# A graph network on one core: the GCN layers collect a slot's four steps in one PSUM bank and add it once, with the degree scale moved behind the sum

## The chip, the cores and the metric

One core of a Trainium2 chip. The metric is the device time of one execution in microseconds (us). The kernel before took 8188.31 us (median of 3 runs, 8181.11 to 8188.47).

## The reference, cut to what matters

There are 50000 nodes of 128 features and 25000 edges, sorted by target. The program runs three GraphSAGE layers, three GCN layers, an MLP over edge aggregates and one attention layer. The change touches the GCN layers and what feeds them:

```python
src, dst, norm = _gcn_norm(edge_index, n)        # self loops added; norm = dinv[src] * dinv[dst]
residual = x @ Wr + br
def _gcn_layer(x, W, b, src, dst, norm, n):
    h = x @ W
    msg = h[src] * norm[:, None]
    out = jax.ops.segment_sum(msg, dst, num_segments=n)
    return out + b
h = jax.nn.relu(_gcn_layer(h, W0, b0, ...)) + residual
h = jax.nn.relu(_gcn_layer(h, W1, b1, ...))
h = jax.nn.relu(_gcn_layer(h, W2, b2, ...))
```

## The kernel before, in words

Nodes lie in 98 blocks (`NB`) of 512; a block is four tiles of 128 nodes (`SUB` = 4), held as 128 x 512 numbers. Edges lie in 196 chunks (`NC`) of 128. Both lists are ordered by node, so the program walks them together: 588 *steps* (`NT`), each one pair of chunk and tile, and four steps make one of 147 *slots* (`SLOTS`). Which chunk and which tile a step has depends on the data, so `plan` works it out on the chip and writes it to a table of integers, `tabs`. Engines read their places out of it into registers while they run.

Each of the six layers (`sage0` to `sage2`, `gcn0` to `gcn2`, all by `conv_layer`) is one sweep over the slots. For slot s:

- GpSimd gathers the chunks' source rows from the table `T` into a ring `G` (one indirect DMA a chunk, 64 KB).
- SyncE's queue loads a one-hot matrix `OH` (256 KB, ring of 4), prefills a ring `AG` of 56 blocks with the nodes' own term from `S` (256 KB, first 98 slots only: `prefill`), loads what else the layer needs, and stores what it makes. It is one queue in program order: a wait of one transfer holds all behind it.
- TensorE (`work`) reads four places and a count of gathers needed (`need`) from `tabs`, waits for the add of slot s-2, multiplies each step's one-hot with its gathered rows into a quarter of the bank `psS[s % 2]` (fp32, each matmul two records in the trace), and in the first 51 slots issues three filler matmuls ahead.
- VectorE (`add`) reads four places, and adds each quarter of the bank, times a weight (`WS`), to its tile in `AG`: four dependent operations, L1466, each waiting for the one before.

A block is complete 51 slots after its number (`OPEN` = 51). From there each slot also carries one block through the epilogue: TensorE transposes (`turn`, L1412), in `gcn0` it also multiplies the residual (`project`, psR), then the next layer's matrix (`multiply`, psO, L1431); ScalarE empties the banks (`evacuate`; `take` writes `To`, and `So` = the same times `dinv2`); SyncE stores `To` into the next `T` and `So` into the next `S` (`store_next`). `To` and `So` are rings of two, so `take` of block b waits until the stores of block b-2 have landed. In `gcn1` VectorE makes `So` out of `To` (`take_bias`, L1535). `sage2` and `gcn2` join the layer with the stream `X` and normalise it (`join`, `stats`, `root`, `invert`, `apply`); `sage2` then goes on to transposes, psO, `To` and `So` for `gcn0`; `gcn2` stores `Hn`.

So a layer has three stretches: the *first* (slots 0 to 50, no epilogue), the *middle* (slots 51 to 97, epilogue and prefills) and the *last* (slots 98 to 146, epilogue without prefills).

The waits are written as counts: `it.wait(pe, added, SUB, -SUB)` is "all adds up to slot s-2".

## Time and profile before

| | us |
|---|---|
| median of 3 runs | 8188.31 |
| the profiled execution, its own time | 8168.03 |
| its span, first to last instruction | 8166.3 |
| `sage2`, first to last matmul into psS | about 2750 to 3473 |
| `gcn0` to `gcn2`, first to last matmul into psS | 3532.7 to 5198.0 |

Share of the span busy: TensorE 74%, VectorE 63%, GpSimd 44%, ScalarE 38%. These are averages over stages with different limits. Times in the timeline are from the start of the span; a row gives start, duration, engine, line, operation, tiles, count, and in brackets how long the engine had been idle and on whom the wait is put down. In tables of windows the clock is the granted TensorE clock as a share of 2.4 GHz, and the DMA share is the mean busy share of the 16 DMA engines.

### The profile page before, as it was taken

The numbers are of one execution on the slowest core, as the hardware profiler recorded it, in microseconds if no ns is written. First come the engines' busy times: TensorE is split into PE (matmuls) and PEld (weight loads), VectorE is DVE, ScalarE is ACT, GpSimd is POOL, SyncE is SP. The second block draws the span as 40 slices with busy tenths as digits, with TensorE's granted clock in tenths as the row PEclk, the third lists the DMA queues.
The fourth block names the chain that finished last, engine by engine and source line by source line (L and its number), as shares of the span: only waits on it lengthen the run. The fifth ranks groups of instructions, "written<-read, shape, count | busy, mean of one in ns | idle before, by whom it ended". The sixth has DMA issues, their size and how long they took to land. (4 is left out here: it accounts for less than half of the span.)

```text
span 8166.3 us, 156189 instructions
## 1 busy us (share of the span) xinstructions
PE 6020.0 (74%) x31021; PEld 4238.6 (52%) x31118; DVE 5142.1 (63%) x17972; ACT 3086.1 (38%) x7991; POOL 3575.4 (44%) x3847
## 2 busy tenths in 40 slices
PE   6769977687979766667766744599999962334998
PEld 1334423566857645545656543488887632223554
DVE  7968779787757666644456667444444335555998
ACT  1522215442513157725614334323232420002887
POOL 1633316354343322142243332245454027776999
PEclk9989969899999988889999965699999975555999
DMA  5033310488788788778777787566665972222554
GB/s 207 1 130 122 119 74 1 167 295 265 264 269 280 240 290 287 256 246 292 247 254 249 249 284 250 189 193 188 192 188 170 328 263 59 60 59 81 164 166 136
DMA packets 885583, 1587.16 MB, mean 194 GB/s; under 512 B 128087, under 2 KB 234482, under 8 KB 884104
## 3 DMA queue, kind: packets, MB, share of 16 engines
q1 hardware_dynamic: 608358, 1158.24, 42.0%
q0 software_dynamic: 109888, 241.89, 11.2%
q10 hardware_dynamic: 167010, 182.94, 6.3%
q8 instruction: 172, 2.82, 0.2%
q14 instruction: 155, 1.27, 0.1%
HBM read 890.73 MB, written 694.61 MB: 194 GB/s over the span
## 5 line engine op out<-in xcount | busy, mean ns | idle before, releaser
L1297 POOL DMA_INDIRECT gcn_G<-T,by_dstother x588 | 559.7, 952 | 1180.6 <-PE gcn_psS L1399 757.9
L1297 POOL DMA_INDIRECT sage_G<-T,by_dstother x588 | 579.1, 985 | 1074.0 <-PE sage_psS L1399 757.0
L1466 DVE SCALAR_TENSOR_TENSOR gcn_AG<-gcn_psS,WS_dinv,gcn_AG 128x128 f32 x1764 | 618.3, 350 | 467.3 <-DVE gcn_AG L1466 248.2
L1466 DVE SCALAR_TENSOR_TENSOR sage_AG<-sage_psS,WS_inv,sage_AG 128x128 f32 x1764 | 617.9, 350 | 462.9 <-DVE sage_AG L1466 220.4
L1399 PE MATMUL gcn_psS<-gcn_G,gcn_OH 128*128 x3528 | 593.1, 321 | 379.2 <-DVE gcn_AG L1466 339.8
L1399 PEld LDWEIGHTS gcn_psS<-gcn_G,gcn_OH 128*128 128x128 f32 x3528 | 529.2, 225 | 464.8 <-issue 443.4
L881 PE MATMUL e_psS<-e_msg,e_same 128*128 128x136 f32 x392 | 156.3, 502 | 585.9 <-issue 430.8
L1755 ACT ACTIVATE mlp_HT<-mlp_psH,m_b 128x512 f32<-128x512 f32 x392 | 269.4, 687 | 772.5 <-PE mlp_psH L1704 772.5
L1399 PEld LDWEIGHTS sage_psS<-sage_G,sage_OH 128*128 128x128 f32 x3528 | 462.7, 196 | 128.5 <-issue 96.9
L1399 PE MATMUL sage_psS<-sage_G,sage_OH 128*128 x3528 | 489.6, 283 | 32.3 <-POOLq L1290 19.4
L1704 PEld LDWEIGHTS mlp_psH<-ident,mlp_R 128*128 128x128 f32 x3136 | 412.8, 192 | 188.3 <-issue 188.3
L1679 POOL DMA_INDIRECT mlp_R<-PRE,ridx x392 | 421.1, 1074 | 192.7 <-issue 110.0
L1737 DVE TENSOR_TENSOR mlp_X<-mlp_psO,mlp_X 128x512 f32<-128x512 f32 x98 | 67.7, 691 | 601.6 <-PE mlp_psO L1715 601.6
L881 PEld LDWEIGHTS e_psS<-e_msg,e_same 128*128 128x128 f32 x392 | 98.2, 311 | 644.3 <-issue 635.9
L1704 PE MATMUL mlp_psH<-ident,mlp_R 128*128 128x128 f32 x3136 | 414.1, 275 | 0.0
L1226 PE MATMUL sage_psO<-s_w,sage_hT 128*128 128x256 f32 x1568 | 380.9, 386 | 41.4 <-ACT sage_So L1623 24.9
L1701 PE MATMUL mlp_psH<-mlp_hT,m_w 128*128 128x512 f32 x784 | 403.0, 596 | 3.9 <-DMA mlp_R<-PRE,ridx 3.9
L778 POOL DMA_INDIRECT e_G<-KV,by_dstother x196 | 192.9, 984 | 413.6 <-SPq L769 348.7
L1715 PE MATMUL mlp_psO<-m_w,mlp_HT 128*128 128x128 f32 x3136 | 366.0, 275 | 0.0
L1616 ACT ACTIVATE gcn_To<-gcn_psO,dinv 128x128 f32<-128x128 f32 x784 | 223.8, 370 | 374.0 <-DMA T<-gcn_To 131.3
L1715 PEld LDWEIGHTS mlp_psO<-m_w,mlp_HT 128*128 128x128 f32 x3136 | 358.0, 192 | 0.0
L922 POOL DMA_INDIRECT pre_G<-in_edge_attr_dram,by_srcother x196 | 202.0, 1031 | 328.7 <-PE pre_psT L989 279.1
(375 smaller groups left out, 15351.8 us busy)
## 6 DMA issues: line engine op xcount, KB each, us to landing
gcn_OH<-OH SPq DMA_DIRECT2D x441, 256.0 KB
sage_AG<-S SPq DMA_DIRECT2D x294, 256.0 KB
T<-sage_To SPq DMA_DIRECT2D x294, 256.0 KB
S<-sage_So SPq DMA_DIRECT2D x294, 256.0 KB
sage_OH<-OH SPq DMA_DIRECT2D x294, 256.0 KB
gcn_AG<-S SPq DMA_DIRECT2D x294, 256.0 KB
PRE<-pre_rows SPq DMA_DIRECT2D x49, 1024.0 KB
T<-gcn_To SPq DMA_DIRECT2D x196, 256.0 KB
```

The costliest lines, as they stand in the source:

```text
L881: ins = nc.tensor.matmul(psS[s][0:EC, 0:W], same[:, s, :], values, start=True, stop=first)
L922: pool.indirect_dma_start(out=G[g % 2][:, m, :], out_offset=None, in_=table, in_offset=bass.IndirectOffsetOnAxis(ap=t["other"][:, c:c + 1] ...
L1226: last = nc.tensor.matmul(psO[2 * s + m // 2][:, m % 2 * 2 * D:(m % 2 + 1) * 2 * D], hT[:, s, m * P:(m + 1) * P], w, start=True, stop=True)
L1297: pool.indirect_dma_start(out=G[:, c % RG * D:(c % RG + 1) * D], out_offset=None, in_=T_in[:, :], in_offset=bass.IndirectOffsetOnAxis(ap=b ...
L1399: last = nc.tensor.matmul(psS[s][:, m * P:(m + 1) * P], OH[:, it.mod(4), m * P:(m + 1) * P], G[:, bass.ds(at[m], D)], start=True, stop=True)
L1466: nc.vector.scalar_tensor_tensor(here, psS[s][:, m * P:(m + 1) * P], WS[:, bass.ds(it.lin(SUB, m), 1)], here, ALU.mult, ALU.add)\
L1616: last = nc.scalar.activation(To[:, s, m, :], psO[s][:, m * P:(m + 1) * P], ACT.Copy, scale=k["dinv"][:, bass.ds(it.lin(SUB, m), 1)])
L1679: pool.indirect_dma_start(out=R[:, s % RL, m, :], out_offset=None, in_=pre, in_offset=bass.IndirectOffsetOnAxis(ap=k["ridx"][:, c:c + 1], ...
L1701: nc.tensor.matmul(psH[g][:, :], k["m_w1"][:, 0, g * P:(g + 1) * P], hT[:, u % 2, :], start=True, stop=True)
L1704: last = nc.tensor.matmul(psH[g][:, m * P:(m + 1) * P], R[:, u % RL, m, g * P:(g + 1) * P], k["ident"][:, :], start=False, stop=True, skip ...
L1715: last = nc.tensor.matmul(psO[s][:, m * P:(m + 1) * P], HT[:, s, g, m * P:(m + 1) * P], k["m_w2"][:, g, :], start=g == 0, stop=g == HG - 1)
L1755: nc.scalar.activation(HT[:, u % 2, g, :], psH[g][:, :], ACT.Relu, bias=k["m_b1"][:, g:g + 1]).then_inc(relud1, 1)
```

## The change

`conv_layer` stays for the three SAGE layers; the GCN layers move to a new function `conv_slots`.

- **One bank, one add.** `plan` makes a second set of places: for each step, its tile's distance from the slot's first tile. TensorE first writes zeros over the whole bank with one bf16 matmul (`zb`, 512 columns), then adds each step's product at its distance (the output address comes from a register). VectorE reads one place and adds all 512 columns to `AG` in one operation. `AG` has one block more (`pad`), which is folded back once (`fold`).
- **The scale behind the sum.** The weight of a GCN edge is `dinv[dst]`, the same for all of a tile's row, so it is applied once a block: VectorE `scale` (128 x 512) in `gcn0` and `gcn1`, and ScalarE `scale_row` (four operations of 128 x 128, in place of one `relu_row` of 128 x 512) in `gcn2`. This is one stage more, so the epilogue starts a slot later.
- **No `S` for `gcn0` and `gcn1`.** The own term is then the same row as in `T`, so `sage2` and `gcn0` make and store no `So` (four ScalarE operations and one 256 KB store a block each) and the prefill of `gcn0` and `gcn1` reads `T`. `gcn1` still makes `So`, by a formula with the new table `root`.
- **TensorE's registers.** The eight places (four chunks, four distances) lie side by side in `tabs` and come with one load; the load of `need` moves behind the zeroing matmul and the fillers (of which two are left beside it).

```diff
-                nc.vector.tensor_tensor(k["dinv2"][:, :], k["dinv"][:, :], k["dinv"][:, :], ALU.mult)
+                nc.vector.tensor_tensor(k["root"][:, :], k["dinv"][:, :], more[:, :], ALU.mult)
...
+                places = lambda x: tabs[32:33, :].rearrange("p (s x k) -> p s x k", x=2, k=SUB)[:, :, x, :]
+                ch.link(nc.vector.tensor_scalar(places(1), slots(wrap[32:33, :]), float(D), None, ALU.mult))
...
# sage2's store_next (conv_layer)
                     store_rows(sp, T_out, To[:, it.mod(2), :, :], it, st[it.mod(2)])
-                    it.wait(sp, outS, 1, 1)
-                    store_rows(sp, S_out, So[:, it.mod(2), :, :], it, ss[it.mod(2)])
+                    if inner:
+                        it.wait(sp, outS, 1, 1)
+                        store_rows(sp, S_out, So[:, it.mod(2), :, :], it, ss[it.mod(2)])
...
# conv_slots, TensorE
+                def work(it):
+                    _, places = nc.values_load_multi_w_load_instructions(
+                        tabs[32:33, bass.ds(it.lin(2 * SUB), 2 * SUB)], ...)
+                    at = places[0:SUB]
+                    to = [nc.s_assert_within(x, 0, (SUB - 1) * P, ...) for x in places[SUB:2 * SUB]]
+                    it.wait(pe, added, 1, -1)
+                    nc.tensor.matmul(psS[s][:, :], k["zb"][:, 0:P], k["zb"][:, :], start=True, stop=True)
+                    if it.first < OPEN:
+                        for _ in range(2):
+                            nc.tensor.matmul(psS[s][:, :], k["filler"][:, 0:P], k["zb"][:, :], start=False, ...)
+                    need = pe.value_load(tabs[64:65, bass.ds(it.lin(), 1)], min_val=1, max_val=NC)
+                    it.wait_ring(pe, oh)
+                    pe.wait_ge(arrived, need)
+                    for m in range(SUB):
+                        here = psS[s][:, bass.ds(to[m], P)] if m else psS[s][:, 0:P]
+                        last = nc.tensor.matmul(here, OH[:, it.mod(4), m * P:(m + 1) * P], G[:, bass.ds(at[m], D)],
+                                                start=False, stop=True, skip_group_check=True)
...
# conv_slots, VectorE
+                def add(it):
+                    at = dve.value_load(tabs[0:1, bass.ds(it.lin(SUB), 1)], min_val=0, max_val=RB * SUB * D - D)
+                    it.wait(dve, done, 1, 1)
+                    here = AG[:, bass.ds(at, BLK)]
+                    nc.vector.tensor_tensor(here, here, psS[s][:, :], ALU.add).then_inc(added, 1)
+                def scale(it):
+                    complete(dve, it)
+                    it.wait(dve, turned, 1, -1)
+                    nc.vector.tensor_tensor(A[:, s, :, :], ring(it).rearrange("p (k d) -> p k d", k=SUB),
+                                            weight[:, bass.ds(it.lin(SUB), SUB)].unsqueeze(2)
+                                            .broadcast_to([P, SUB, D]), ALU.mult).then_inc(scaled, 1)
...
# conv_slots, ScalarE (gcn2)
+                def scale_row(it):
+                    complete(act, it)
+                    it.wait(act, joined, 1, -1)
+                    for m in range(SUB):
+                        last = nc.scalar.activation(Z[:, s, m, :], ring_tile(it, m), ACT.Relu,
+                                                    scale=weight[:, bass.ds(it.lin(SUB, m), 1)])
...
-        conv_layer(nc, k, "gcn0", by_dst, "gcn", T[1], S[1], dinv, bias=k["g_b"][:, 0:1], w_next=g_w(1),
-                   T_out=T[0], S_out=S[0], w_res=g_w(3), res_bias=k["g_b"][:, 2:3], gT_in=GT)
+        conv_slots(nc, k, "gcn0", by_dst, T[1], T[1], dinv, bias=k["g_b"][:, 0:1], w_next=g_w(1), T_out=T[0],
+                   w_res=g_w(3), res_bias=k["g_b"][:, 2:3], gT_in=GT)
```

What stands in a row on TensorE in the middle of `gcn0`, from one slot's psO to its next psO. `tabs` is the table of places, an `ISA` row sets addresses from registers. Before:

```order
L1431 MATMUL gcn_psO<-g_w,gcn_hT 128x128 x4
L1384 TENSOR_LOAD tabs
L1387 TENSOR_LOAD tabs
L1387 ISA x2
L1399 ISA
L1399 MATMUL gcn_psS<-gcn_G,gcn_OH 128x128
...
L1412 MATMUL gcn_psT<-ident,gcn_AG 128x128 x4
L1419 MATMUL gcn_psR<-gcn_gT,g_w 128x512
```

And now:

```order
L1753 MATMUL gcn_psO<-g_w,gcn_hT 128x128 x4
L1708 TENSOR_LOAD tabs
L1716 MATMUL gcn_psS<-zb 128x512
L1721 TENSOR_LOAD tabs
L1721 ISA x2
L1726 ISA
L1726 MATMUL gcn_psS<-gcn_G,gcn_OH 128x128
...
L1735 MATMUL gcn_psT<-ident,gcn_A 128x128 x4
L1743 MATMUL gcn_psR<-gcn_gT,g_w 128x512
```

There are two loads in both; the second has moved behind the zeroing matmul, and so behind the wait for the add of slot s-2 that the zeroing matmul carries. The first now fetches eight registers instead of four.

On VectorE at the same place, one slot of the loop of `gcn0`. Before:

```order
L1482 SCALAR_TENSOR_TENSOR gcn_hT<-gcn_psR,g_b,gcn_hx 128x512 [waits ln0_nnormed]
L1457 ISA
L1457 TENSOR_LOAD tabs
L703 REGISTER_ALU
L1466 ISA [waits ln0_out,sort_by_srcr_edge]
L1466 SCALAR_TENSOR_TENSOR gcn_AG<-gcn_psS,WS_dinv,gcn_AG 128x128
L703 REGISTER_ALU
L1466 ISA [waits ln0_out]
L1466 SCALAR_TENSOR_TENSOR gcn_AG<-gcn_psS,WS_dinv,gcn_AG 128x128
```

And now:

```order
L1773 TENSOR_LOAD tabs
L1773 ISA x2
L1783 ISA [waits sort_by_srcr_edge,sort_by_srcr_ring3,ln0_nshifted]
L1783 TENSOR_TENSOR gcn_AG<-gcn_AG,gcn_psS 128x512
L1794 TENSOR_TENSOR gcn_A<-gcn_AG,dinv 128x512 [waits ln0_nrooted,sort_by_srcr_edge]
L1803 SCALAR_TENSOR_TENSOR gcn_hT<-gcn_psR,g_b,gcn_hx 128x512 [waits sage0_outS,sage0_ss0,ln0_nnormed]
```

Four adds of 128 columns, each with its own wait for the one before, have become one add and one scale of 512 columns; one register load is left in both.

## Rows read from the trace of the kernel before

**Rows 1.** Table of windows, adds of line 1466 alone (four a slot): window, length, busy (count), clock, DMA share, GB/s

```profile
2450.00:2550.00 100.00, 38.12 (x110) 1.00 0.95 310
3000.00:3350.00 350.00, 78.57 (x224) 0.86 0.85 284
3550.00:3640.00 90.00, 52.43 (x150) 1.00 0.86 264
3680.00:4020.00 340.00, 102.93 (x294) 0.97 0.85 276
4240.00:4440.00 200.00, 63.10 (x180) 0.92 0.78 253
4450.00:4600.00 150.00, 60.06 (x172) 0.99 0.75 244
4760.00:4960.00 200.00, 57.12 (x163) 0.50 0.87 285
4980.00:5180.00 200.00, 56.67 (x162) 0.50 0.73 231
```

**Rows 2.** Timeline of TensorE in the first stretch of `gcn1`

```profile
4120.64 1.05 PE L1399 MATMUL gcn_psS<-gcn_G,gcn_OH 128*128 x8
4122.03 0.82 PE L1391 MATMUL gcn_psS<-filler 128*128 128x512 bf16 x3 [0.34 <-DVE gcn_AG L1466]
```

**Rows 3.** Timeline of VectorE at the same place

```profile
4120.18 1.80 DVE L1466 SCALAR_TENSOR_TENSOR gcn_AG<-gcn_psS,WS_dinv,gcn_AG 128x128 f32 x4 [0.26 <-DVE gcn_AG L1466]
```

**Rows 4.** Timeline of TensorE in the middle of `gcn0`

```profile
3907.40 1.15 PE L1399 MATMUL gcn_psS<-gcn_G,gcn_OH 128*128 x8 [0.48 <-issue]
...
3909.68 1.05 PE L1431 MATMUL gcn_psO<-g_w,gcn_hT 128*128 128x128 f32 x8
3911.32 0.93 PE L1399 MATMUL gcn_psS<-gcn_G,gcn_OH 128*128 x6 [0.59 <-DVE gcn_AG L1466]
```

**Rows 5.** Timeline of all engines in the middle stretch of `gcn1`

```profile
4334.60 0.35 SPq L1132 DMA_DIRECT2D T<-gcn_To  x1
...
4337.70 1.14 ACT L1616 ACTIVATE gcn_To<-gcn_psO,dinv 128x128 f32<-128x128 f32 x4 [3.45 <-issue]
...
4338.99 1.14 DVE L1535 SCALAR_TENSOR_TENSOR gcn_So<-gcn_To,dinv,g_row 128x128 f32<-128x128 f32 x4 [2.05 <-ACT gcn_To L1616]
...
4342.31 0.35 DVE L1466 SCALAR_TENSOR_TENSOR gcn_AG<-gcn_psS,WS_dinv,gcn_AG 128x128 f32 x1 [0.16 <-DVE gcn_AG L1466]
...
4343.50 0.35 SPq L1132 DMA_DIRECT2D T<-gcn_To  x1
```

**Rows 6.** Timeline of VectorE in the last stretch of `gcn2`

```profile
5100.89 0.35 DVE L1466 SCALAR_TENSOR_TENSOR gcn_AG<-gcn_psS,WS_dinv,gcn_AG 128x128 f32 x1 [0.92 <-PE gcn_psS L1399]
...
5102.68 0.68 DVE L1497 TENSOR_TENSOR gcn_X<-gcn_X,gcn_Z 128x512 f32<-128x512 f32 x1
...
5104.81 0.16 DVE L1519 SCALAR_TENSOR_TENSOR gcn_nm<-gcn_mv,gcn_rs 128x4 f32<-128x4 f32 x1
5105.57 0.35 DVE L1466 SCALAR_TENSOR_TENSOR gcn_AG<-gcn_psS,WS_dinv,gcn_AG 128x128 f32 x1 [0.60 <-PE gcn_psS L1399]
```

**Rows 7.** Timeline of TensorE in the last stretch of `gcn2`

```profile
5102.90 2.07 PE L1399 MATMUL gcn_psS<-gcn_G,gcn_OH 128*128 x8 [2.94 <-DVE gcn_AG L1466]
```

**Rows 8.** Timeline of ScalarE in the last stretch of `gcn2`

```profile
5104.95 1.63 ACT L1599 ACTIVATE gcn_Hn<-gcn_X,gcn_nm,gcn_rs 128x128 f32<-128x128 f32 x4
```

**Rows 9.** Groups by line in `sage2`, 3000 to 3350 us: busy, mean ns, idle before, releaser

```profile
L1627 ACT ACTIVATE sage_So<-sage_psO,dinv 128x128 f32<-128x128 f32 x224 | 64.8, 397 | 0.0
L1616 ACT ACTIVATE sage_To<-sage_psO,dinv 128x128 f32<-128x128 f32 x224 | 63.8, 368 | 44.4 <-PE sage_psO L1431 38.9 <-DMA S<-sage_So 5.5
L1571 ACT ACTIVATE sage_hT<-sage_psT 128x512 f32<-128x512 f32 x56 | 33.4, 597 | 55.7 <-PE sage_psT L1412 55.7
```

**Rows 10.** Waits in `gcn0`, 3700 to 4000 us: total, times, longest

```profile
ACT gcn_To L1616 <- DMA S<-gcn_So: 82.4, 45, 4.4
```

**Rows 11.** Groups by line and shape: an add of a whole bank elsewhere in the program

```profile
L1737 DVE TENSOR_TENSOR mlp_X<-mlp_psO,mlp_X 128x512 f32<-128x512 f32 x98 | 67.7, 691 | 601.6 <-PE mlp_psO L1715 601.6
```

More of the change, by code:

```diff
@@ L1388, in work @@
                     it.wait(pe, added, SUB, -SUB)
-                    if it.first < OPEN or ends and nxt:
+                    if it.first < OPEN or ends:
                         for _ in range(3):
@@ new lines, in apply, with take @@
+                def apply(it):
+                    s, u = it.mod(2), it.mod(RX)
+                    it.wait(act, shifted, 1, 1)
+                    it.wait(act, turned, 1, -1)
+                    for m in range(SUB):
+                        last = nc.scalar.activation(Hn[:, s, m, :], X[:, u, m, :], ACT.Relu,
+                                                    bias=nm[:, s, m:m + 1], scale=rs[:, s, m:m + 1])
+                    last.then_inc(normed, 1)
+                def take(it):
+                    s = it.mod(2)
+                    it.wait(act, mult, 1, 1)
+                    it.wait_ring(act, st, 2)
+                    if ends:
+                        for m in range(SUB):
+                            last = nc.scalar.activation(To[:, s, m, :], psO[s][:, m * P:(m + 1) * P], ACT.Copy,
+                                                        scale=k["dinv"][:, bass.ds(it.lin(SUB, m), 1)])
+                        last.then_inc(out, 1)
+                        return
+                    for h in range(2):
+                        last = nc.scalar.activation(To[:, s, 2 * h:2 * h + 2, :], halves(psO, it, h)[:, :, 0, :],
+                                                    ACT.Copy)
+                    last.then_inc(out, 1)
+                    if row_bias is None:
+                        it.wait_ring(act, ss, 2)
+                        for h in range(2):
+                            last = nc.scalar.activation(So[:, s, 2 * h:2 * h + 2, :], halves(psO, it, h)[:, :, 1, :],
+                                                        ACT.Copy)
+                        last.then_inc(outS, 1)
@@ L1618, in take @@
                     last.then_inc(out, 1)
-                    if row_bias is not None:
-                        return
-                    if two:
-                        for h in range(2):
-                            last = nc.scalar.activation(So[:, s, 2 * h:2 * h + 2, :], halves(psO, it, h)[:, :, 1, :],
-                                                        ACT.Copy)
-                    else:
-                        for m in range(SUB):
-                            last = nc.scalar.activation(So[:, s, m, :], psO[s][:, m * P:(m + 1) * P], ACT.Copy,
-                                                        scale=k["dinv2"][:, bass.ds(it.lin(SUB, m), 1)])
@@ L1629, in take @@
-                    last.then_inc(outS, 1)
                 stages = []
                 if ends:
-                    if not sage:
-                        stages += [(OPEN, NB, relu_row)]
-                    stages += [(OPEN + 2, NB, root), (OPEN + 4, NB, apply)]
+                    stages += [(OPEN, NB, scale_row), (OPEN + 3, NB, root), (OPEN + 5, NB, apply)]
                 if nxt:
-                    lag = OPEN + 4 if ends else OPEN
-                    stages += [(lag, NB, evacuate), (lag + (2 if inner or proj else 1), NB, take)]
+                    lag = OPEN + 5 if ends else OPEN + 1
```

452 lines of the change are left out of this document (323 added, 129 removed).

## The prediction

> **What bounds the kernel now.** I read the table of windows first: it gives the pace of each stretch, since every slot has four adds on line 1466 [rows 1]. Length over a quarter of the count is the time of a slot. `sage2` takes 350/56 = 6.25 us, the first stretch of a GCN layer 90/37.5 = 2.40, the rest of `gcn0` 340/73.5 = 4.63, `gcn1` 4.44 in the middle and 3.49 in the last stretch, `gcn2` 4.91 and 4.94. No stretch has the DMA engines at the 0.95 share and 310 GB/s that the second row (`sage1`) shows can be had, so something else sets each pace. The waits and the timeline say what; I followed each stretch round until it closed on itself.
>
> *First stretch.* VectorE's four adds take 1.80 us and 0.26 of idle follows [rows 3]: 2.06 at best. Later in the stretch a register-computed wait lies between them and it is 2.40 [rows 1]. TensorE is close behind: from the start of psS to the next filler 1.39 us pass, though the matmuls last 1.05 [rows 2]; in that gap its sequencer loads registers. The fillers start 0.05 us after the last add ends (4120.18 + 1.80 = 4121.98, 4122.03) [rows 2, 3], so VectorE is the one that is waited for.
>
> *`gcn0`, rest.* TensorE unheld goes round in 3.92 us (psS 3907.40 to psS 3911.32), of which psO to psS is 1.64 for 1.05 of matmul, the two register loads again [rows 4]. The observed 4.63 is longer because `take` waits for the store of `So` two blocks back: 82.4 us in 300, 1.3 a slot [rows 10].
>
> *`gcn1`.* The ring closes over the stores: T store 4334.60, `To` 4337.70 once the older store has landed, `So` on VectorE 4338.99, four adds to 4342.66, T store 4343.50 [rows 5]. That is 8.9 us and carries two slots: 4.45, the observed 4.44.
>
> *`gcn2`.* VectorE goes round by itself: adds to join 1.79, join to the last small operation 2.13, then 0.76 to the next add, for a 0.16 us operation; this is its register load. Sum 4.68 [rows 6]. TensorE needs 2.07 at the low level of its clock, 1.2 GHz (0.50 in the window) [rows 1, 7], and hides.
>
> *`sage2`.* ScalarE goes round by itself. For 56 blocks `So` takes 64.8 us, and it idles 55.7 for the transposes and 44.4 ahead of `To` [rows 9]. Per block `So` is 1.16. VectorE's own round is that of `gcn2` plus `leak_row`, another 128 x 512 operation, priced as the join's 0.68 and a few hundredths: 4.68 + 0.71 = 5.39 [rows 6].
>
> **The change part by part.** Slots are 51 in a first stretch, 47 in a middle, 49 in a last. Bytes of a slot follow from the transfers: 0.262 MB for each of 256 KB, and 196/147 gathers of 64 KB, 0.087.
>
> *One add for four.* A 128 x 512 add with a PSUM operand took 0.691 us [rows 11], against 1.80. First stretch, three times: VectorE falls to 0.69 plus the 0.76 of its register load, 1.45. TensorE takes over: 2.05 less the part of the 1.39 that is `need`'s load, now behind fillers that last 0.82 [rows 2]; I take 0.3 off, 1.75. The transfers (0.612 MB) at 310 GB/s take 1.97, and that binds. At 0.86 busy for 2.40 us, a share of 0.97 gives 2.13. I take 2.10. Gain 153 x 0.30 = 46.
>
> *`gcn0`, rest.* The store of `So` and four ScalarE operations go, and with them the wait. Transfers are 4 x 0.262 + 0.087 = 1.136 MB in the middle, 3.67 us at 310 GB/s. VectorE has 0.69 + 0.69 + 0.75 and stays under 3.0. TensorE's 3.92 binds; the zeroing matmul (0.82/3 = 0.27) [rows 2] lies in the shadow of `need`'s load, which was there already. I take 4.05. Gain 96 x 0.58 = 56.
>
> *`gcn1`.* The 8.9 us ring loses 1.80 - 0.69 = 1.1; `scale` (0.69) falls where VectorE idled 2.05 for `To` [rows 5]. 7.8/2 = 3.9, transfers 3.67; taken 3.95. Last stretch: adds and `So` were 1.80 + 1.14, now 0.69 + 0.69 + 1.14, 0.4 less; half shows, 3.30. Gain 47 x 0.49 + 49 x 0.19 = 32.
>
> *`gcn2`.* VectorE: 4.68 - 1.79 + 0.70 = 3.59. ScalarE: `scale_row` for `relu_row`; four such operations cost 1.63 as `Hn` [rows 8] or 4 x 0.37 as `To` [rows 9], so with `Hn` and the square root about 3.4. Middle stretch: 1.398 MB, 4.51 us at 310 GB/s, so transfers bind: 4.55. Last: 1.136 MB, 3.66; with three bounds within 0.3 I take 3.80. Gain 47 x 0.36 + 49 x 1.14 = 73. TensorE at the low level: 2.07 plus 1.39 plus 0.27 is 3.73, so it is late next if the loads are dearer.
>
> *`sage2`, which is not rewritten but makes no `So`.* ScalarE's 6.25 loses 1.16: 5.1. VectorE's 5.39 then binds, transfers 1.660 MB, 5.35. Taken 5.55. Gain 96 x 0.70 = 67.
>
> *One stage more* in each GCN layer: three more slots of drain at about 3 us, -9. `plan`, `pad`, `fold` and the new tables: some operations once, under 2 us, taken as nothing between -2 and +2.
>
> Sum 46 + 56 + 32 + 73 + 67 - 9 = 265.
>
> **The register loads, where a rule speaks against the change.** TensorE now loads nine registers a slot for five. The trace shows only the 1.39 and 1.64 us gaps with two loads in each [rows 2, 4], not what four more registers cost; bounds are 0 (a load costs by the instruction) and 1.39/5 = 0.28 a register, 1.11 a slot. VectorE's load of four costs about 0.6 beyond the 0.16 operation it follows [rows 6], which is nearly half of TensorE's 1.39 with two loads of four and one. By the number of instructions the two agree, by that of registers they don't so well, so I take 0 to 0.1 and put it in the rounding above. The Trainium skill, "Runtime: NRT & Kernel Launch", Instruction fetch mechanics, puts such a load at some 200 ns for each register. By it a slot would cost 0.8 us more on TensorE, and by the straight line of the third rival the time would be about 8162. "DMA: Bandwidth & Descriptors", Latency and other measured facts, in the same skill gives a load a floor of about 600 ns, by which two loads stay two loads and the sum stays.
>
> **The rivals.**
>
> *Transfers and jitter give less* (0.25). The share is 0.85 to 0.87 in five of the eight windows [rows 1]; if that is what short mixed transfers reach when loads and gathers must wait for ring space, the first stretches gain nothing (-46), the middle of `gcn2` nothing (-17). Against it: `sage1` has 0.95 for 100 us. 265 - 63 = 202: 7986.
>
> *The new bounds are reached* (0.15). First 1.97, `sage2` 5.39, `gcn0` 3.92, `gcn2` last 3.59, `gcn1` 3.9 and 3.1: 20 + 15 + 12 + 10 + 12 = 69 more, 7854. Against it: today's stretches run 0.05 to 0.3 over their own rounds.
>
> *Registers cost by the piece, and it gets slower* (0.07). Place: between psO and psS on TensorE. At 1.11 us a slot the first stretch takes 2.05 - 0.28 + 1.11 = 2.88 (+73), the rest of `gcn0` 3.92 + 1.11 = 5.03 (+38), `gcn1`, whose round is `gcn0`'s without the residual matmul, about 4.2 (-11, +35), `gcn2` 3.73 + 1.11 = 4.84 (-8). With `sage2` -67 and the drain +9 this is +69: 8257. It decides from 0.22 us a register.
>
> *`sage2` does not gain* (within the first rival): if SyncE's queue, not ScalarE, held it, 67 is lost: 7990.
>
> **How the numbers follow.** The sum is made against the profiled execution, 8168.03 of its own time (span 8166.3), 20 us or 0.25% under the median of the runs, 8188.31. 8188 - 265 = 7923; predicted 7925. My forecast, 7870 to 7975, has 0.50; the rivals 0.25, 0.15 and 0.07; 0.03 for what I don't see. The range 7820 to 8030 takes in both mild rivals with their spread and leaves the slow one out. A measurement here tells a difference from about 0.2%, 16 us. Faster 0.92: all but the slow rival above its point and part of the unseen; within 0.2% 0.02; slower 0.06.
>
> **What would show it.** (1) One add a slot at 0.69 us. (2) First stretches at 2.1 us a slot with a DMA share of 0.95; if 2.4 with 0.86, the first rival. (3) `gcn0` after slot 51 at 4.05, TensorE without a wait but its loads; psO to psS still about 1.6; if 2.5 or more, registers cost by the piece. (4) `gcn1` 3.95 and 3.30. (5) `gcn2` 4.55, then 3.80. (6) `sage2` 5.55, idle before `To` no longer; this is 67 us outside the rewritten function, and the prediction is wrong by it if ScalarE was not the bound there. What would make it wrong most: a wait that now sits behind TensorE's zeroing matmul and exposes `need`'s load in every slot, about 0.3 to 0.6 us where TensorE binds.

## The result and the profile after

| | us |
|---|---|
| before, median (4 runs beside those of the change) | 8186.69 (8181.11 to 8188.47) |
| after, median (4 runs) | 7955.49 (7952.41 to 7979.68) |
| ratio | 0.9728, 95% interval [0.9714, 0.9741] |
| span of the profiled execution, before and after | 8166.3 and 7950.6 |

The change makes the kernel 231 us faster; 7925 was predicted. The span fell by 215.7 us. The table of windows for the adds of the changed kernel answers to [rows 1]. In the GCN layers there is now one add a slot (line 1783), in `sage2` still four (line 1437). Columns: window, length, busy (count), clock, DMA share, GB/s.

```profile
3000.00:3300.00 300.00, 72.31 (x206) 0.90 0.80 260
3480.00:3560.00 80.00, 23.39 (x34) 1.00 0.86 267
3600.00:3850.00 250.00, 46.05 (x67) 1.00 0.86 274
4070.00:4220.00 150.00, 26.80 (x39) 0.99 0.85 272
4250.00:4400.00 150.00, 29.56 (x43) 1.00 0.78 252
4620.00:4770.00 150.00, 21.32 (x31) 0.50 0.86 282
4800.00:4950.00 150.00, 25.11 (x37) 0.50 0.86 281
```

Length over count is the time of a slot: 80/34 = 2.35 us in a first stretch, where it was 2.40, and 250/67 = 3.73 in the rest of `gcn0`, where it was 4.63. None of these windows comes near a share of 0.95.

Windows lie inside a stretch and leave out its ends, which are quicker: before the change, slots 48 to 54 of `gcn0` still took 2.24 us each. So for the balance I took whole stretches, from the start of the add of slot 0 to that of slot 51, on to slot 98 and on to slot 146:

| stretch | before, us a slot | after | gain, us | predicted gain |
|---|---|---|---|---|
| first, three times | 2.34, 2.38, 2.33 | 2.33, 2.33, 2.33 | 3.5 | 46 |
| `gcn0`, middle and last | 4.50, 4.45 | 3.70, 3.59 | 79 | 56 |
| `gcn1`, middle and last | 4.31, 3.50 | 3.97, 3.44 | 19 | 32 |
| `gcn2`, middle and last | 4.82, 4.87 | 4.74, 4.09 | 41 | 73 |
| `sage2`, middle and last | 6.22, 6.22 | 5.82, 5.70 | 43 | 67 |
| drains between the layers from `sage2` on | | | 4 | -9 |
| `sage0`, first to last add | | | 15 | not foreseen |

These are 205 us of the 216; the rest is spread over the program in pieces of 3 us and less.

*First stretch.* TensorE and then VectorE in the first stretch of `gcn0`, after (start, duration, engine, line, operation, tiles, count, idle time before):

```profile
3519.93 1.15 PE L1726 MATMUL gcn_psS<-gcn_G,gcn_OH 128*128 x8 [0.27 <-issue]
3521.17 0.38 PE L1716 MATMUL gcn_psS<-zb 128*128 128x512 bf16 x1
3521.39 0.59 PE L1719 MATMUL gcn_psS<-zb,filler 128*128 128x512 bf16 x2
3522.25 1.15 PE L1726 MATMUL gcn_psS<-gcn_G,gcn_OH 128*128 x8 [0.27 <-issue]
```

```profile
3521.42 0.69 DVE L1783 TENSOR_TENSOR gcn_AG<-gcn_AG,gcn_psS 128x512 f32 x1 [1.83 <-PE gcn_psS L1726]
3523.54 0.69 DVE L1783 TENSOR_TENSOR gcn_AG<-gcn_AG,gcn_psS 128x512 f32 x1 [1.44 <-PE gcn_psS L1726]
```

VectorE's add is 0.69 us as predicted, and VectorE now idles 1.4 to 1.8 us for TensorE. TensorE goes round in 2.32 us (3519.93 to 3522.25). So VectorE handed the bound to TensorE at nearly the same pace.

*`gcn0`, rest.* TensorE there, after, from psO to psS in a slot in which nothing holds it:

```profile
3713.44 1.05 PE L1753 MATMUL gcn_psO<-g_w,gcn_hT 128*128 128x128 f32 x8
3714.33 0.38 PE L1716 MATMUL gcn_psS<-zb 128*128 128x512 bf16 x1
3714.54 1.05 PE L1726 MATMUL gcn_psS<-gcn_G,gcn_OH 128*128 x8
```

These are 1.10 us, where the prediction had 1.6, with both register loads in between. ScalarE, after:

```profile
3781.93 1.14 ACT L1904 ACTIVATE gcn_To<-gcn_psO,dinv 128x128 f32<-128x128 f32 x4 [2.35 <-DMA T<-gcn_To]
```

and the waits from 3600 to 3850 us (total, times, longest):

```profile
ACT gcn_To L1904 <- DMA T<-gcn_To: 127.3, 61, 3.9
```

The wait for the landing of `So`'s store [rows 10] is gone, and one for the landing of `To`'s own store stands in its place: 127 us in 250.

*`gcn2`, last stretch.* VectorE, after, the counterpart of [rows 6]:

```profile
4861.07 0.69 DVE L1783 TENSOR_TENSOR gcn_AG<-gcn_AG,gcn_psS 128x512 f32 x1 [1.52 <-PE gcn_psS L1726]
...
4864.00 0.16 DVE L1832 SCALAR_TENSOR_TENSOR gcn_nm<-gcn_mv,gcn_rs 128x4 f32<-128x4 f32 x1
4865.24 0.69 DVE L1783 TENSOR_TENSOR gcn_AG<-gcn_AG,gcn_psS 128x512 f32 x1 [1.08 <-PE gcn_psS L1726]
```

From the small operation to the add 1.24 us pass, where it was 0.76 [rows 6]. The bracket names TensorE; `dve_const` below shows that it is VectorE's own register load.

### The profile page after: what moved, and what is told of

Same layout as the page of the kernel before. It is cut to its first block and busy times, and to the rows that moved or that the text cites. A ratio compares the mean times of both kernels' runs of the same rounds, so it can differ in the third digit from the quotient of the medians.

```text
span 7950.6 us, 152818 instructions
## 1 busy us (share of the span) xinstructions
PE 6093.8 (77%) x31386; PEld 4198.6 (53%) x31386; DVE 4956.8 (62%) x16851; ACT 2968.8 (37%) x7501; POOL 3590.9 (45%) x3847
## 5 line engine op out<-in xcount | busy, mean ns | idle before, releaser
L1726 PEld LDWEIGHTS gcn_psS<-gcn_G,gcn_OH 128*128 128x128 f32 x3528 | 510.0, 221 | 350.6 <-issue 347.9
L1783 DVE TENSOR_TENSOR gcn_AG<-gcn_AG,gcn_psS 128x512 f32 x441 | 303.3, 688 | 478.6 <-PE gcn_psS L1726 364.6
```

Source lines behind the costliest of these rows:

```text
L1726: last = nc.tensor.matmul(here, OH[:, it.mod(4), m * P:(m + 1) * P], G[:, bass.ds(at[m], D)], start=False, stop=True, skip_group_check=True)
L1783: nc.vector.tensor_tensor(here, here, psS[s][:, :], ALU.add).then_inc(added, 1)
```

## The experiments

Where the first stretches are given, they are the mean of the three GCN layers in us a slot; pairs are middle and last stretch. Times are medians of 4 runs, and ratios are to runs of the kernel before taken beside them. The runs of one kernel below lie 2 to 23 us apart. Stretches come from one profiled execution each; one that an experiment leaves alone differs by up to 7 us after slot 51 from one execution to another.

### What sets the first stretches

**need_first**: the load of `need` back ahead of the wait and the zeroing matmul.

```diff
+                    need = pe.value_load(tabs[64:65, bass.ds(it.lin(), 1)], min_val=1, max_val=NC)
                     it.wait(pe, added, 1, -1)
                     nc.tensor.matmul(psS[s][:, :], k["zb"][:, 0:P], k["zb"][:, :], start=True, stop=True)
...
-                    need = pe.value_load(tabs[64:65, bass.ds(it.lin(), 1)], min_val=1, max_val=NC)
```

> The changed kernel with one thing undone: TensorE loads the gather count ahead of the wait for the add, as before, and not behind the zeroing matmul and fillers. First stretches of the GCN layers run at 2.33 us a slot in the changed kernel; 1.21 from the start of psS to the zeroing matmul and 1.11 from there to psS. Theory A (TensorE's sequencer sets the round, and a load costs about 0.6 us wherever it stands): 1.21 becomes about 1.8 and 1.11 about 0.65, the round 2.4 to 2.5, the first stretches 5 to 25 us longer in all, the whole 7960 to 7990. Rival B (the transfers set 2.33, at a DMA share of 0.86): the round stays 2.33 and the time 7955. Rival C (the load behind the fillers is exposed and its new place costs): the round falls below 2.2 and the whole is 20 us or more faster.

Measured: 7949.83 us (7949.24 to 7951.13), ratio 0.9713 [0.9697, 0.9730]; first stretches 2.32, `gcn0` 3.66 and 3.61.

```profile
3518.70 1.05 PE L1726 MATMUL gcn_psS<-gcn_G,gcn_OH 128*128 x8
3520.39 0.38 PE L1717 MATMUL gcn_psS<-zb 128*128 128x512 bf16 x1 [0.63 <-issue]
3520.61 0.59 PE L1720 MATMUL gcn_psS<-zb,filler 128*128 128x512 bf16 x2
3521.04 1.05 PE L1726 MATMUL gcn_psS<-gcn_G,gcn_OH 128*128 x8
```

Both loads now stand between psS and the zeroing matmul: 1.69 us there and 0.65 after it, for 1.24 and 1.08 in the changed kernel. The round is 2.34 in these rows, for 2.32. The gaps moved as in theory A, but the round did not grow, as that forecast; round and time are as rival B had them, and `four_regs` rules out B's cause. The load takes the same time on TensorE's sequencer in either place, and the 0.8 us of zeroing and fillers make the round no shorter.

**four_regs**: one load of four registers, the four products to constant quarters of the bank.

```diff
-                        tabs[32:33, bass.ds(it.lin(2 * SUB), 2 * SUB)], ...
+                        tabs[32:33, bass.ds(it.lin(2 * SUB), SUB)], ...
...
-                        here = psS[s][:, bass.ds(to[m], P)] if m else psS[s][:, 0:P]
+                        here = psS[s][:, m * P:(m + 1) * P]
```

> The changed kernel, but TensorE loads only the four places of the chunks (four registers instead of eight) and writes each step to its own quarter of the bank at a constant place; sums land in wrong tiles where a chunk crosses no tile, so this leaves out the distances. Theory A1 (a register load costs by the register, 0.1 to 0.28 us each): the gap from psS to the zeroing matmul falls from 1.21 by 0.4 or more, first stretches fall from 2.33 to 1.95 or to the transfers' 2.0, the whole is 40 to 100 us faster. A2 (it costs by the instruction): all stays within 0.1 us a slot, the whole 7940 to 7960. Rival B (transfers): stays at 2.33 although the gap shrinks, TensorE then waits.

Measured: 7899.00 us (7894.70 to 7904.47), ratio 0.9652 [0.9635, 0.9669]; first stretches 2.02, the rest of each GCN layer within 4 us of the changed kernel. TensorE:

```profile
3518.25 1.15 PE L1723 MATMUL gcn_psS<-gcn_G,gcn_OH 128*128 x8 [0.24 <-issue]
3519.24 0.38 PE L1713 MATMUL gcn_psS<-zb 128*128 128x512 bf16 x1
...
3520.29 1.15 PE L1723 MATMUL gcn_psS<-gcn_G,gcn_OH 128*128 x8 [0.24 <-issue]
```

The sums land in wrong tiles, since the distances are left out. Four registers and three addresses made from them cost 0.31 us a slot, so 0.08 a register with its address, and only where TensorE's sequencer is waited for. This is theory A1, and the transfers did not set 2.33.

**one_load**: the eight registers stay; `need` takes the table entry of the first step's distance, which is always 0 and never read, so the second load goes.

```diff
+                    places(1)[:, :, 0], ct[32:33, :].rearrange("p (s k) -> p s k", k=SUB)[:, :, SUB - 1],
+                    float(NC - 1), 1.0, ALU.min, ALU.add)
...
-                    need = pe.value_load(tabs[64:65, bass.ds(it.lin(), 1)], min_val=1, max_val=NC)
+                    need = nc.s_assert_within(places[SUB], 1, NC)
```

> The changed kernel, in which the gather count of a slot takes the table entry of the first step's output place, which nothing reads (it is always 0), so TensorE loads eight registers in one load and none besides; the bounds of the count are still asserted behind the fillers. Theory A, TensorE's sequencer sets the first stretches (2.33 us a slot, with 1.24 us from the last step to the zero product and 1.11 us from there to the first step): without the second load these take 2.0 to 2.2 us a slot, 20 to 50 us less in three stretches, 7905 to 7935 us. Theory B, what costs is the number of registers and their use in addresses, and the second load's own price is hidden behind zero product and fillers: 2.27 to 2.33 us a slot, 7945 to 7955 us. After slot 51 nothing moves by either.

Measured: 7893.71 us (7888.25 to 7895.13), ratio 0.9647 [0.9631, 0.9663]; first stretches 1.92, the rest of each GCN layer within 8 us of the changed kernel. TensorE, and below it the window of the adds there (columns as above):

```profile
3520.19 1.05 PE L1729 MATMUL gcn_psS<-gcn_G,gcn_OH 128*128 x8
3521.18 0.38 PE L1719 MATMUL gcn_psS<-zb 128*128 128x512 bf16 x1
...
3522.01 0.97 PEld L1729 LDWEIGHTS gcn_psS<-gcn_G,gcn_OH 128*128 128x128 f32 x8 [0.53 <-issue]
3522.02 1.15 PE L1729 MATMUL gcn_psS<-gcn_G,gcn_OH 128*128 x8
```

```profile
3475.00:3560.00 85.00, 30.03 (x44) 1.00 0.95 315
```

TensorE's wait for gathered rows in that window (total, times, longest), and a round later on without such a wait:

```profile
PE gcn_psS L1729 <- POOLq L1630: 9.2, 12, 1.7
```

```profile
3544.76 1.05 PE L1729 MATMUL gcn_psS<-gcn_G,gcn_OH 128*128 x8
...
3546.36 1.06 PE L1729 MATMUL gcn_psS<-gcn_G,gcn_OH 128*128 x8
```

One load of one register cost at least 0.41 us a slot (2.33 to 1.92), as much as five more registers in a load would. The 0.41 is a lower bound, since TensorE's round is now 1.83 in the first rows and 1.60 in the last, 0.5 to 0.7 less than 2.32, and the transfers bind: share 0.95, 315 GB/s, and 0.612 MB at that rate are 1.94 us. The first stretch has reached the bound that the prediction gave it (1.97). Theory A was right about the cause and too careful about the size (2.0 to 2.2, 7905 to 7935 us).

### What VectorE's load costs

**dve_const**: VectorE adds at a constant place.

```diff
-                    at = dve.value_load(tabs[0:1, bass.ds(it.lin(SUB), 1)], min_val=0, max_val=RB * SUB * D - D)
...
-                    here = AG[:, bass.ds(at, BLK)]
+                    here = AG[:, RB * BLK:]
```

> The changed kernel, but VectorE's add of a GCN slot goes to a constant place (the spare block) and its register load is gone; this leaves out where the sums belong. In the last stretch of gcn2 a slot takes 4.09 us, of which 1.24 to 1.51 lie between the last small operation and the add. Theory A (that time is the register load, and VectorE's own round sets the pace): the slot falls to 3.3 to 3.7, the middle to 4.5 (transfers), the whole 20 to 45 us faster. Rival D (VectorE waits for TensorE's matmuls at the low clock, work and add in turn): gcn2 stays within 0.15 us a slot. First stretches stay at 2.33 by either.

Measured: 7903.25 us (7900.66 to 7908.84), ratio 0.9659 [0.9643, 0.9676]; first stretches 2.33, `gcn1` 3.83 and 3.39, `gcn2` 4.33 and 3.60.

```profile
4803.64 0.16 DVE L1831 SCALAR_TENSOR_TENSOR gcn_nm<-gcn_mv,gcn_rs 128x4 f32<-128x4 f32 x1
4803.81 0.69 DVE L1782 TENSOR_TENSOR gcn_AG<-gcn_AG,gcn_psS 128x512 f32<-128x512 f32 x1
```

The sums go to the wrong place, which leaves the rest of the work as it is. From the small operation to the add 0.17 us now, for 1.24. TensorE's share of the work is the same, so the wait was the load, and rival D is out. In `gcn2` that is 43 us, and the whole gives 52 where theory A had 20 to 45. It is again a lower bound. In the last stretch of `gcn2` (4771 to 4944 us) something other than VectorE sets the 3.60: VectorE waits 25.6 us for ScalarE's `Hn`, and ScalarE 29.1 us for the landing of `Hn`'s store, at a DMA share of 0.94 (total, times, longest):

```profile
ACT gcn_Hn L1892 <- DMA HA<-gcn_Hn: 29.1, 34, 2.2
DVE gcn_rs L1829 <- ACT gcn_Hn L1892: 25.6, 30, 2.2
```

**dve_unchecked**: the same register by the unchecked form of the load, without the two bounds instructions behind it.

```diff
-                    at = dve.value_load(tabs[0:1, bass.ds(it.lin(SUB), 1)], min_val=0, max_val=RB * SUB * D - D)
+                    _, (at,) = nc.values_load_multi_w_load_instructions(
+                        tabs[0:1, bass.ds(it.lin(SUB), 1)], engines=(mybir.EngineType.DVE,), min_val=0,
+                        max_val=RB * SUB * D - D, skip_runtime_bounds_check_because="a ring's places, wrapped")
```

> The changed kernel, in which VectorE loads the one place of its add with the unchecked form of the load (one load instruction, no two instructions for the bounds behind it), at the same place in its queue. Theory A, the two bounds instructions are what made the load dearer (1.24 us from the small product to the add in gcn2, against 0.76 us with four unchecked registers before): gcn2 after slot 51 falls from 4.74 and 4.09 us a slot by 0.2 to 0.4 us, so 20 to 40 us and 7915 to 7935 us in all. Theory B, the load itself waits behind the small product whatever its form: gcn2 stays at 4.74 and 4.09, the kernel at 7955 within 5 us. First stretches, gcn0 and gcn1 are the same by both.

Measured: 7942.28 us (7939.47 to 7945.16), ratio 0.9708 [0.9692, 0.9725]; `gcn2` 4.69 and 3.84, so 14 us less there, below the 20 to 40 of theory A and above theory B. The groups of the adds in `gcn2`, last stretch, changed kernel and this one (busy, mean ns, idle before, releasers):

```profile
L1783 DVE TENSOR_TENSOR gcn_AG<-gcn_AG,gcn_psS 128x512 f32 x37 | 25.4, 688 | 41.3 <-PE gcn_psS L1726 30.6 <-issue 7.3 <-ACT gcn_Z L1874 3.4
```

```profile
L1785 DVE TENSOR_TENSOR gcn_AG<-gcn_AG,gcn_psS 128x512 f32 x40 | 27.5, 688 | 33.6 <-PE gcn_psS L1726 18.6 <-issue 13.1 <-ACT gcn_Z L1876 1.9
```

1.12 us of idle an add against 0.84: the two bounds instructions cost about 0.28, the load the larger part.

### Where the layers' gain came from

**sage2_alone**: the kernel before, in which `sage2` alone makes and stores no `So` and `gcn0` prefills from `T`.

```diff
-                   w_next=g_w(0), T_out=T[1], S_out=S[1], ...   # sage2
+                   w_next=g_w(0), T_out=T[1], ...
...
-        conv_layer(nc, k, "gcn0", by_dst, "gcn", T[1], S[1], dinv, ...
+        conv_layer(nc, k, "gcn0", by_dst, "gcn", T[1], T[1], dinv, ...
```

> The kernel before with one part of the change alone: sage2 makes and stores no So, and gcn0 prefills from T instead of S (its weights stay as they were, so the own term is off by a factor). Theory: this is all that makes sage2 shorter (middle and last stretch 591 us before, 547 in the changed kernel): 6.22 us a slot falls to 5.7 to 5.8, the whole is 8187 less 40 to 55, about 8140. Rival E (the gain in sage2 is the memory traffic of what follows or chance): sage2 stays above 6.1. gcn0 keeps its 425 us after slot 51, since it still stores So.

Measured: 8124.26 us (8114.84 to 8126.95), ratio 0.9923 [0.9906, 0.9940]; `sage2` 5.83 and 5.78, `gcn0` 4.56 and 4.46. It gives 56 us, and `sage2` runs as in the changed kernel: that term is `So`'s alone. Of the 56, 39 lie in `sage2` and 9 in the gap behind it.

**four_adds**: the changed kernel with each slot's add in four, each behind the landing of the one before.

```diff
-                    here = AG[:, bass.ds(at, BLK)]
-                    nc.vector.tensor_tensor(here, here, psS[s][:, :], ALU.add).then_inc(added, 1)
+                    for m in range(SUB):
+                        if m:
+                            it.wait(dve, quarter, SUB - 1, m)
+                        here = AG[:, bass.ds(at + m * P, P)]
+                        nc.vector.tensor_tensor(here, here, psS[s][:, m * P:(m + 1) * P], ALU.add)\
+                          .then_inc(quarter if m < SUB - 1 else added, 1)
```

> The changed kernel, in which each slot's one add of 128x512 is made as four adds of 128x128 to places a constant apart, each behind the landing of the one before, with the one register load as it is (the result is the same). Theory A, the one add is what the layers gained by: about 0.7 to 1.2 us a slot more on VectorE (350 ns each and the waits between, against 688 ns) shows in gcn0 and gcn2 after slot 51, 20 to 50 us in gcn0 and 60 to 100 in gcn2, 8040 to 8110 us in all. Theory B, VectorE has slack in gcn0 and gcn1 (TensorE and the store's landing set them), so these move by less than 10 us each, and gcn2 alone shows it: 8010 to 8040 us. By both, the first stretches stay at 2.33 us, since TensorE sets them, unless the longer add comes into the handover of the two banks.

Measured: 8052.74 us (8048.39 to 8063.57), ratio 0.9839 [0.9820, 0.9858], 97 us more. From first to last add `gcn0` takes 473.6 us for 464.8, `gcn1` 501.7 for 470.0, `gcn2` 598.4 for 537.8. After slot 51 `gcn0` has 6 us more, `gcn1` 28, `gcn2` 57. Theory B held for `gcn0` and missed `gcn1`; the total falls under A. In `gcn1` and `gcn2` this is more than the whole change gained there after slot 51 (19 and 41): other parts of it cost time, in `gcn2` the checked load (`dve_const`).

**gcn0_twice**: `gcn0` stores each `To` a second time, and ScalarE waits for both landings.

```diff
                     store_rows(sp, T_out, To[:, it.mod(2), :, :], it, st[it.mod(2)])
+                    if twice is not None:
+                        store_rows(sp, twice, To[:, it.mod(2), :, :], it, ss[it.mod(2)])
...
                     it.wait_ring(act, st, 2)
+                    if twice is not None:
+                        it.wait_ring(act, ss, 2)
```

> The changed kernel, in which gcn0 stores each block of To a second time, into the S table that no later layer reads, and ScalarE waits for both landings before it writes To again; no second evacuation and no extra wait on TensorE (the result is the same). Theory A, most of gcn0's 79 us comes from the second store that is gone, its traffic and its landing: gcn0 after slot 51 rises from 3.70 and 3.59 us a slot to 4.1 or more, 40 to 80 us, 7995 to 8035 us in all. Theory B, it comes from the adds and the evacuation of So (one add for four, the bank each, 1.0 us less of VectorE's time a slot): gcn0 stays below 3.85, the kernel below 7975 us.

Measured: 8004.89 us (8000.96 to 8016.31), ratio 0.9790 [0.9773, 0.9806]; `gcn0` 4.14 and 4.08, 44 us more in it. Theory A.

**gcn0_so**: `gcn0` makes, waits for and stores `So` as before; the one add stays.

```diff
+                    if S_out is not None and row_bias is None:
+                        it.wait_ring(act, ss, 2)
...
+                        for m in range(SUB):
+                            last = nc.scalar.activation(So[:, s, m, :], psO[s][:, m * P:(m + 1) * P], ACT.Copy,
+                                                        scale=k["dinv"][:, bass.ds(it.lin(SUB, m), 1)])
+                        last.then_inc(outS, 1)
```

> The changed kernel, in which gcn0 makes a second table again as the kernel before did: ScalarE evacuates each block a second time into So, SyncE stores it to the S table that no later layer reads, ScalarE waits for that store's landing ahead of To, and TensorE's products wait for the second evacuation. The one add a slot stays (the result is the same). Theory A, nearly all of gcn0's gain is this second table (four_adds moved gcn0 by some 5 us, a bare second store by 43): gcn0 after slot 51 rises from 3.70 and 3.59 us a slot to 4.4 or more, 65 to 85 us, 8020 to 8040 us in all. Theory B, the second store's traffic and landing are all of it and the second evacuation lies in ScalarE's wait: gcn0 comes to the 4.14 and 4.08 of gcn0_twice, 8005 us.

Measured: 8037.42 us (8034.66 to 8039.82), ratio 0.9827 [0.9811, 0.9844]; `gcn0` 4.46 and 4.50, to 0.05 us what it took before the change (4.50 and 4.45), with one add in place of four. The wait of [rows 10] is back (here 3600 to 3850 us):

```profile
ACT gcn_To L1906 <- DMA S<-gcn_So: 102.5, 53, 3.5
```

So all 79 us of `gcn0` came from `So`, about 44 from its store and its landing and the rest from the second evacuation between; the one add gave nothing there while `So` was made. Theory A.

**ss_before**: `sage0` waits for the landing of the `S` store ahead of the copies of `To` again, as it did before the change. This line of the diff was not in the prediction.

```diff
                     it.wait_ring(act, st, 2)
+                    if row_bias is None and S_out is not None:
+                        it.wait_ring(act, ss, 2)
...
-                        it.wait_ring(act, ss, 2)
```

> The changed kernel, in which ScalarE waits for the landing of the S store before the copies of To again, as the kernel before did, and not between To and So (sage0 alone is touched; no other layer both stores S and makes So on ScalarE). Theory A, sage0's unforeseen gain comes from this place: sage0 after slot 51 goes back from 3.67 and 3.24 us a slot to 3.81 and 3.38, some 14 us, 7969 us in all. Theory B, it comes from something else (tables, drain, neighbours): sage0 stays and the kernel with it, 7955 within 5 us.

Measured: 7972.26 us (7962.74 to 7978.31), ratio 0.9742 [0.9725, 0.9758]; `sage0` takes 482.7 us from first to last add for 461.8 in the changed kernel and 476.5 before. Its unforeseen gain of 15 us is this wait's place. Putting it back cost 21 us in `sage0` (theory A had 14), 6 more than the kernel before needed; that rest was not looked into.

### What still waits, and a faster kernel

**lean**: `one_load` and `dve_unchecked` together, and in `gcn2` VectorE's load ahead of the reciprocal, which waits for ScalarE's square root.

```diff
-                stages = [(0, 1, pad), (2, SLOTS, add), (OPEN + RB, 1, fold)]
+                stages = [(0, 1, pad), (2, SLOTS, place)]
+                if ends:
+                    stages += [(OPEN + 5, NB, invert)]
+                stages += [(2, SLOTS, add), (OPEN + RB, 1, fold)]
```

> The changed kernel with one load of eight registers a slot on TensorE (as in one_load), the unchecked load of VectorE's place (as in dve_unchecked), and in gcn2 that load moved ahead of the reciprocal and the small product, so that it lies in VectorE's wait for ScalarE's square root. Theory A, a load costs by where it stands: gcn2 comes to what the constant place gave, 4.3 and 3.6 us a slot, 43 us less than the changed kernel, and with one_load's 62 us the whole is 7850 us, within 10. Theory B, the load costs VectorE its time wherever it stands: gcn2 stays at the 4.7 and 3.8 us of dve_unchecked, the whole at 7880 us.

Measured: 7856.14 us (7849.40 to 7864.56), ratio 0.9597 [0.9578, 0.9616]; first stretches 1.91, `gcn2` 4.44 and 3.61. VectorE in `gcn2`:

```profile
4785.84 0.38 DVE L1832 BATCH_NORM_AGGREGATE gcn_mv<-gcn_st 128x2 f32<-128x6 f32 x4 [0.19 <-DVE gcn_st L1826]
4786.46 0.18 DVE L1839 RECIPROCAL gcn_rs<-gcn_sd 128x4 f32<-128x4 f32 x1 [0.24 <-issue]
4786.67 0.16 DVE L1841 SCALAR_TENSOR_TENSOR gcn_nm<-gcn_mv,gcn_rs 128x4 f32<-128x4 f32 x1
4786.94 0.69 DVE L1792 TENSOR_TENSOR gcn_AG<-gcn_AG,gcn_psS 128x512 f32 x1
```

0.27 us from the small operation to the add, and 0.24 of idle before the reciprocal: in the last stretch the load costs what the constant place cost, nearly nothing. Theory A, though the middle stays 0.1 us above the 4.33 of the constant place.

**lean_ring4**: `lean` with four buffers of `To` in the GCN layers for two.

```diff
-            To = tile(ph, "To", 2)
+            To = tile(ph, "To", 4)
...
-                    it.wait_ring(act, st, 2)
+                    it.wait_ring(act, st, 4)
```

> The kernel called lean with four buffers of To in place of two in the gcn layers, so that ScalarE waits for the landing of the store four blocks back and not two. Theory A, the landing of the T store (243 us of ScalarE's idle time in gcn0 and gcn1) sets the round there: gcn0 after slot 51 falls from 3.7 to 3.3 us a slot or less and gcn1 likewise, 20 to 60 us less than lean. Theory B, TensorE's and VectorE's chains or the transfers set it and ScalarE's wait is slack: within 10 us of lean.

Measured: 7802.40 us (7793.88 to 7816.47), ratio 0.9525 [0.9508, 0.9543], the fastest of all; `gcn0` 3.27 and 3.29, `gcn1` 3.86 and 3.19, 34 and 12 us less than `lean`. All engines from 3600 to 3850 us (busy and count, clock, DMA share, GB/s), the changed kernel and this one:

```profile
3600.00:3850.00 250.00, 232.74 (x1544) 182.22 (x1544) 136.81 (x202) 113.74 (x330) 88.45 (x91) 1.00 0.86 274
```

```profile
3600.00:3850.00 250.00, 250.00 (x1747) 210.79 (x1746) 156.39 (x229) 138.59 (x380) 105.62 (x104) 1.00 0.93 304
```

The first number after the length is TensorE's busy time: 250 of 250 us. The store's landing had set `gcn0`; with four buffers TensorE does. The transfers are a rival here, so the two stretches stand apart, middle first (adds alone, line 1793):

```profile
3560.00:3722.00 162.00, 35.35 (x53) 1.00 1.00 343
3722.00:3880.00 158.00, 32.82 (x49) 1.00 0.84 258
```

In the middle the DMA engines are full too, but without the prefills, at a share of 0.84, the pace is the same (3.27 and 3.29): TensorE sets it. `gcn1` gave less than theory A had.

## Why the prediction was right in the whole and wrong in its terms

- **The time** (7925 for 7955.49) is within 0.4%, but because misses of both signs met: -43, +23, -13, -32, -24 in the five terms, +13 in the drain and +15 for `sage0` (the sum 265 came to 205; pieces elsewhere gave 11 more, and the medians differ by 231 us where the profiled executions differ by 216). That the sum came so near is luck. Some 39 of the 265 us were never there: the paces before, read from windows, were up to 0.15 us above those of whole stretches (4.63 for 4.48 in `gcn0`).
- **First stretches (46 us, measured 3.5).** That the add would take 0.69 and VectorE's share fall held, and so did the transfers' bound, once nothing stood before it (`one_load`: 1.92). The step that failed is "TensorE takes over: 2.05 less the part of the 1.39 that is `need`'s load, now behind fillers that last 0.82; I take 0.3 off, 1.75". It goes round in 2.32. Nothing of the load was hidden (`need_first`), and four more registers with their addresses added 0.31 (`four_regs`). Nor was 2.05 TensorE's own round: it is the pace of VectorE's adds in [rows 3], for which TensorE waited. With four registers and one, as before, TensorE goes round in 2.02 (`four_regs`), so that number was near by chance. The first rival gave this stretch the right result, no gain, for a cause that `four_regs` and `one_load` rule out: it named transfers.
- **Register loads (0 to 0.1 us).** 0.31 a slot, 47 us over the three stretches. It was inside my outer bounds, but three times the 0.1 that I took at most, and went into the rounding where it should have had a term. At 0.08 a register it stays below the 0.22 from which the slow rival decides. The Trainium skill ("Runtime: NRT & Kernel Launch", Instruction fetch mechanics) has some 200 ns a register, in an account of loads that fill registers from HBM; here, from a table on the core, it is under half of that where the registers come in one load. The floor of about 600 ns a load in the Trainium skill ("DMA: Bandwidth & Descriptors", Latency and other measured facts) is nearer, and the trace fits it: taking out the single-register load shortened TensorE's round from 2.32 to 1.60 in the rows of `one_load` without a wait.
- **`gcn0` after slot 51 (4.05, measured 3.70 and 3.59).** That the second store's landing was the bound was right (`gcn0_so`). The step "TensorE unheld goes round in 3.92", of which psO to psS is 1.64, "the two register loads again", failed: in the changed kernel, with both loads still there, psO to psS is 1.10 when nothing holds TensorE, and its shortest rounds are 3.30, as in `lean_ring4`, where nearly all are. Whether the idle 0.59 in [rows 4] was the loads, or VectorE's add as the row puts it, no run tells apart. And the prediction let the whole wait for a landing go with `So`, though `To` has a ring of two and a store of its own; that wait took over at 3.6 to 3.7.
- **`gcn1` (3.95 and 3.30, measured 3.97 and 3.44).** The middle is right to 0.02. The gain came out smaller since a window had given 4.44 before for a stretch that took 4.31 as a whole, and the last stretch has TensorE's second load on its path: it takes 3.23 in `one_load` and 3.21 in `lean`, and only 3.39 in `dve_const`, without VectorE's. The prediction had no term for it.
- **`gcn2` (4.55 and 3.80, measured 4.74 and 4.09).** The round 3.59 was built with 0.76 for the load. One add exposes more: 1.12 us of idle an add, for 0.81 before (19.1 + 9.9 us of 36 slots from 5000 to 5180), and 3.60 came when the load was gone (`dve_const`) or early (`lean`). That this equals the predicted round is chance: VectorE's own round without the load is some 0.5 shorter (25.6 us of waiting for ScalarE in 48 slots), and the landing of `Hn`'s store comes before it. Why one checked register costs VectorE more than four unchecked ones did is shown only in part: 0.28 us is the bounds instructions. The rest of it was not told apart. In the middle, 4.33 in `dve_const` went below the 4.51 that the transfers were to allow, for which see the last section.
- **`sage2` (5.55, measured 5.82 and 5.70).** The cause was right and alone sufficed (`sage2_alone`). VectorE's round was mis-sized, as far as the profile tells, since no run changed it: I carried `gcn2`'s 4.68 over with one operation more. In the profile the four dependent adds there idle 74.5 us in 51 slots, 1.45 a slot, where the rows of `gcn2` had given 0.99 (0.60, and 1.79 less four times 0.35); the difference of 0.46 on top of 5.39 is the miss. Of the 74.5 us, 18.5 are put down to TensorE, so not all of it is VectorE's own:

```profile
L1437 DVE SCALAR_TENSOR_TENSOR sage_AG<-sage_psS,WS_inv,sage_AG 128x128 f32 x206 | 72.3, 351 | 74.5 <-issue 31.4 <-DVE sage_AG L1437 19.5 <-PE sage_psS L1381 18.5
```

- **The drain (-9, measured +4).** The gap from `sage2`'s last add to `gcn0`'s first shrank from 59.6 to 51.9 us. It is 50.3 in `sage2_alone`, so that came with the missing `So`. The stage more does show behind `gcn1`, where the gap to `gcn2` grew from 22.2 to 27.9 us. Behind `gcn0` the gap is 28.2 before, 32.3 in `gcn0_so` and 26.1 in the changed kernel: 4 us for the stage, and 6 given back by the missing `So`. Behind `gcn2`, which the +4 does not count, it grew by 0.5, from 20.9 to 21.4 up to the next matmul. So as far as `gcn0_so` tells, the stages cost some 10 us, about the 9 forecast; the gains from `So` had no term.

## What to carry to other kernels

When one engine's work is cut, write out the next engine's round twice: once with every instruction of its sequencer, once with its matmuls alone. Here the longer one counted. In the first stretch the sequencer's was longer (2.32 for 1.60), and moving a load behind matmuls hid nothing of it; after slot 51 of `gcn0` the matmuls' was longer (3.30), and both loads were hidden. Here a load cost by the instruction first (0.41 us or more for one of one register) and by the register second (0.08), so put all that a step needs in one row of a table, and issue it ahead of a wait that is there anyway. When the longer of two waits for landing stores goes, the shorter one is next; ask what the ring of two allows before taking the gain as the engines' own. And take the pace of a stretch from its first to its last slot, not from a window inside.

## What the runs showed of the hardware

- On TensorE, zeroing and fillers of 0.8 us in front of a register load hid nothing of it while its sequencer was the bound (round 2.32 with the load ahead of them or behind). After slot 51 of `gcn0` the same loads cost nothing: `one_load` and `four_regs` left 3.6 to 3.8 us a slot, and psO to psS took 1.10 us with both loads between.
- Four 128 x 128 adds with constant distances took 287 ns each and 1.58 us in all with their waits, for 0.69 in one (`four_adds`).
- The prediction took 310 GB/s for the most that the transfers reach. That was the rate of `sage1` at a share of 0.95; `lean_ring4` moved 343 GB/s at a share of 1.00 in the middle of `gcn0`, so the prediction's 3.67 us a slot was no bound there, and a slot took 3.27.
- In `dve_const` the middle of `gcn2` took 4.33 us a slot as a whole, less than the 4.51 that I had taken as the transfers' bound from 1.398 MB a slot. The rate was 312 GB/s over the whole middle, which makes 1.35 MB a slot; the window below, inside it, has 120/26 = 4.62 us a slot. Why fewer bytes moved than counted was not looked into.

```profile
4580.00:4700.00 120.00, 17.86 (x26) 0.51 0.92 310
```
